# A graph network's third layer: edge messages split into three bf16 parts for the chunk sums

## The chip, the cores and the metric

The program runs on 1 core of one Trainium2 chip. The metric is the device time of one execution in microseconds; the time before is the median of 3 runs. The engines are PE (TensorE, with its weight loads shown apart as PEld), DVE (VectorE), ACT (ScalarE), POOL (GpSimd) and SP (SyncE); all of them run their own list of instructions and wait for each other through semaphores.

## The reference

Four graph layers run one after the other over the same 200000 edges, sorted by destination, and 6250 nodes of 64 features. Each layer normalizes `x`, applies relu and adds its result to `x`. The third layer (`L2` in the names) is the one that changes:

```
features = H[id_Xe[0]]
M_in = jnp.concatenate([features, Xe], axis=1)
Y = jax.nn.relu(M_in @ M_W.T + M_b)
Z = jax.ops.segment_sum(Y, id_Xe[1], num_segments=H.shape[0])
U_in = jnp.concatenate([H, Z], axis=1)
H_next = jax.nn.relu(U_in @ U_W.T + U_b)
```

`id_Xe` is the pair of source and destination of every edge, `Xe` has 64 features per edge. `Y` is the message of an edge, `Z` the sum of the messages that arrive at a node. All values are f32.

## The kernel before, in words

The edges are padded to 1568 chunks of 128. `layer2` first writes a node table `tab_l` (the node half of the message product, with the bias) to HBM, then `sum_chunks` runs the edge loop, then `combine_chunks` makes node sums out of the chunks' sums.

In `sum_chunks` eight chunks (G = 8) make a group, and two groups (`s` = 0 and 1) make a body; `steps` runs 98 bodies, `u` = 0 to 97, which alternate between `h` = 0 and `h` = 1. Two bodies belong to one block of 128 rows of the adjacency matrix, `A`, which this loop also transposes for the fourth layer, half a block in each body; that work is independent of the messages. A body does, on each engine and in this order:

- POOL (line 1149): for each group eight indirect DMAs, one per chunk, which fetch 128 rows of `tab_l` into `gl` by the indices in `ixs`. POOL waits for the indices and for the group's `t1` two bodies earlier.
- SP (lines 1041 to 1051): loads of `a`, of the indices, of the destinations `dall` (every partition holds the destinations of the whole group) and of the edge features `ea`, for bodies ahead.
- PE: the edge products of both groups into `pb` (line 1081, 16 matmuls in f32), 6 or 7 blocks of transposes of `a` into `pt` (line 1091, matmuls against a bf16 identity), and at last for each group eight products `pm = S^T msg` (line 1099), each of which waits for its group's messages.
- DVE, for each group: `S` (line 1063), a 128 x 128 matrix per chunk that is 1 where two edges of the chunk have the same destination, made by comparing `dall` with the column of destinations; then `t1 = pb + gl` (line 1069), once the gathers have landed.
- ACT: evictions of the transposes (line 1113), then for both groups `msg = relu(t1)` (line 1123), then for both groups the eviction of `pm` (line 1130) and its store (line 1132).

There are two buffers each of `pb` and `pm` (one per group) and four each of `S`, `gl`, `t1` and `msg`. The product with `S` and its f32 messages is this:

```
for j in range(G):
    mm = nc.tensor.matmul(pm[s][:, j, :], S[h * R + s][:, j, :], msg[h * R + s][:, j, :],
                          start=True, stop=True)
mm.then_inc(s_mm[s], 1)
```

A record of PE is a weight load or a pass; one f32 matmul leaves two records of either kind in the trace. The first layer's edge loop, `edge_loop` (lines 661 to 902), gathers in the same way on POOL and has its own operations on DVE; the prediction reads some of them.

Of the kernel before, what the change touches and what calls it, by code (L numbers as in the profile page):

```python
# [6 lines left out]
BF16 = mybir.dt.bfloat16  # L7
I32 = mybir.dt.int32
F16 = mybir.dt.float16
ALU = mybir.AluOpType  # L10
ACT = mybir.ActivationFunctionType
AX_X = mybir.AxisListType.X

P = 128
D = 64
# [5 lines left out]
G = 8  # L21
# [60 lines left out]
def wait_reuse(eng, sem, value):  # L82

    if not (isinstance(value, int) and value == 0):
        eng.wait_ge(sem, value)
# [40 lines left out]
def spread(ap, shape):  # L126
    return ap.to_broadcast(shape)
# [415 lines left out]
def edge_loop(nc, g):  # L543
# [9 lines left out]
    with Stage(nc, "att") as st:  # L553
# [7 lines left out]
        with Stage(nc, "attc") as sc:  # L561
# [35 lines left out]
        xe = [st.sb(f"xe{k}", [P, GQ, D]) for k in range(NQ)]  # L597
        S = [st.sb(f"S{s}", [P, GB, P]) for s in range(R)]
        gl = [st.sb(f"gl{s}", [P, GB, D]) for s in range(R)]
# [19 lines left out]
        s_S, s_pl, s_t1, s_L, s_LT, s_sub, s_exp, s_back, s_xb, s_exm, s_msg, s_sum, s_ev, s_top = (st.sem(k) for k in (  # L619
            "S", "pl", "t1", "L", "LT", "sub", "exp", "back", "xb", "exm", "msg", "sum", "ev", "top"))  # L620
        s_ends = st.sem("ends")
# [11 lines left out]
        with st.block() as block:  # L633
# [35 lines left out]
            def _(pe):  # L669
# [24 lines left out]
                def expand(t, j):  # L694
                    k = t % NQ
                    mm = nc.tensor.matmul(pl[k % 2][:, j * D:(j + 1) * D], S[t // NQ][:, k * GQ + j, :], xe[k][:, j, :],  # L696
                                          start=False, stop=j == GQ - 1, skip_group_check=True)
# [13 lines left out]
                def sums(b, s, q, js):  # L711
# [5 lines left out]
                    for j in js:  # L717
                        mm = nc.tensor.matmul(pm[:, j * W0:(j + 1) * W0], S[s][:, q * GQ + j, :],  # L718
                                              msg[:, q * GQ + j, :], start=True, stop=True)
# [36 lines left out]
            def _(dve):  # L756
                v = nc.vector

                def same(i, t):
                    s, k = divmod(t, NQ)  # L760
                    n = i * SL + t
                    if not known(n, SL):
                        dve.wait_ge(s_sum, n + (1 - SL))
                    dve.wait_ge(s_dall[k], i * (16 * R) + (16 * s + 16))
                    v.tensor_tensor(S[s][:, k * GQ:(k + 1) * GQ, :], dall[k][:, :, :],
                                    spread(dst[:, bass.ds(i * (R * GB) + t * GQ, GQ)].unsqueeze(2), [P, GQ, P]),
# [200 lines left out]
def sum_chunks(nc, g, name, wb):  # L967
# [3 lines left out]
    with Stage(nc, name) as st:  # L971
        R, RB = 2, 4
# [8 lines left out]
        ixs = [st.sb(f"ixs{s}", [P, G], I32) for s in range(RB)]  # L981
        dall = [st.sb(f"dall{s}", [P, G, P], I32) for s in range(RB)]
        ea = [st.sb(f"ea{s}", [D, G * P]) for s in range(RB)]
        S = [st.sb(f"S{s}", [P, G, P]) for s in range(RB)]
        gl = [st.sb(f"gl{s}", [P, G, D]) for s in range(RB)]
        t1 = [st.sb(f"t1{s}", [P, G, D]) for s in range(RB)]
        msg = [st.sb(f"msg{s}", [P, G, D]) for s in range(RB)]
        o = [st.sb(f"o{s}", [P, G, D]) for s in range(RB)]
        a = [st.sb(f"a{s}", [P, NP], BF16) for s in range(R)]
        at = [st.sb(f"at{s}", [P, NT, P], BF16) for s in range(R)]  # L990
        pb = [st.ps(f"pb{s}", [P, G, D]) for s in range(R)]
        pm = [st.ps(f"pm{s}", [P, G, D]) for s in range(R)]
        pt = [st.ps(f"pt{k}", [P, 512]) for k in range(TB)]
        s_c, s_k, s_one, s_go, s_tp, s_tv = (st.sem(k) for k in ("c", "k", "one", "go", "tp", "tv"))
        s_msg, s_mm, s_ev, s_a, s_st, s_mb, s_t1 = (
            [st.sem(f"{k}{s}") for s in range(R)] for k in ("msg", "mm", "ev", "a", "st", "mb", "t1"))
        s_da, s_S, s_out, s_ea, s_ix = ([st.sem(f"{k}{s}") for s in range(RB)] for k in ("da", "S", "out", "ea", "ix"))
        s_gl = [st.gather_sem(g, f"gl{s}") for s in range(RB)]

        def wait_earlier(eng, sem, u):  # L1000

            if not (isinstance(u, int) and u < 2):
                eng.wait_ge(sem, u - 1)
# [29 lines left out]
        with st.block() as block:  # L1033
# [21 lines left out]
            @block.vector  # L1055
            def _(dve):
                def body(u, dt, b, n, h):
                    for s in range(R):
                        c0 = u * (R * G) + s * G
                        q = h * R + s  # L1060
                        wait_earlier(dve, s_mm[s], u)
                        dve.wait_ge(s_da[q], dt * 16 + 16)
                        nc.vector.tensor_tensor(
                            S[q][:, :, :], dall[q][:, :, :],
                            spread(dst[:, bass.ds(c0, G)].unsqueeze(2), [P, G, P]), ALU.is_equal)\
                            .then_inc(s_S[q], 1)
                        dve.wait_ge(s_mb[s], u + 1)
                        dve.wait_ge(s_gl[q], dt * (16 * G) + 16 * G)
                        nc.vector.tensor_tensor(t1[q][:, :, :], pb[s][:, :, :], gl[q][:, :, :], ALU.add)\  # L1069
                            .then_inc(s_t1[s], 1)  # L1070

                steps(dve, body)

            @block.tensor
            def _(pe):
                def body(u, dt, b, n, h):
                    for s in range(R):
                        wait_reuse(pe, s_t1[s], u)
                        pe.wait_ge(s_ea[h * R + s], dt * 16 + 16)
                        for j in range(G):  # L1080
                            mm = nc.tensor.matmul(pb[s][:, j, :], ea[h * R + s][:, j * P:(j + 1) * P], wbs[:, :],  # L1081
                                                  start=True, stop=True)
                        mm.then_inc(s_mb[s], 1)
                    if h == 0:
                        pe.wait_ge(s_a[b], n * 16 + 16)
                    for k in halves[h]:
                        before = k - TB if k >= TB else max(j for j in range(NK) if j % TB == k % TB) - NK
                        if before >= 0 or not (isinstance(dt, int) and dt == 0):
                            pe.wait_ge(s_tv, dt * NK + (before + 1))
                        for m, q in enumerate(blocks[k]):  # L1090
                            mm = nc.tensor.matmul(pt[k % TB][:, m * P:(m + 1) * P], a[b][:, q * P:(q + 1) * P],  # L1091
                                                  eye[:, :], start=True, stop=True)
                        mm.then_inc(s_tp, 1)
                    for s in range(R):
                        wait_reuse(pe, s_ev[s], u)
                        pe.wait_ge(s_S[h * R + s], dt + 1)
                        pe.wait_ge(s_msg[s], u + 1)
                        for j in range(G):
                            mm = nc.tensor.matmul(pm[s][:, j, :], S[h * R + s][:, j, :], msg[h * R + s][:, j, :],  # L1099
                                                  start=True, stop=True)  # L1100
                        mm.then_inc(s_mm[s], 1)

                steps(pe, body)

            @block.scalar
            def _(act):
                def body(u, dt, b, n, h):
                    if h == 0:
                        wait_reuse(act, s_st[b], n * 16)
                    for k in halves[h]:  # L1110
                        r = blocks[k]
                        act.wait_ge(s_tp, dt * NK + (k + 1))
                        nc.scalar.activation(at[b][:, r[0]:r[-1] + 1, :],  # L1113
                                             pt[k % TB][:, 0:len(r) * P].rearrange("p (m e) -> p m e", e=P), ACT.Copy)\
                            .then_inc(s_tv, 1)
                    if h == 1:
                        act.wait_ge(s_tv, dt * NK + NK)
                        act.dma_start(g.AT[bass.ds(dt * P, P), :], at[b][:, :, :].rearrange("p t e -> p (t e)"))\
                            .then_inc(s_st[b], 16)
                    for s in range(R):  # L1120
                        wait_earlier(act, s_mm[s], u)
                        act.wait_ge(s_t1[s], u + 1)
                        nc.scalar.activation(msg[h * R + s][:, :, :], t1[h * R + s][:, :, :], ACT.Relu)\  # L1123
                            .then_inc(s_msg[s], 1)
                    for s in range(R):
                        c0 = u * (R * G) + s * G
                        q = h * R + s
                        wait_reuse(act, s_out[q], dt * 16)
                        act.wait_ge(s_mm[s], u + 1)
                        nc.scalar.activation(o[q][:, :, :], pm[s][:, :, :], ACT.Copy).then_inc(s_ev[s], 1)  # L1130
                        act.wait_ge(s_ev[s], u + 1)
                        act.dma_start(tot_rows(g, c0), o[q][:, :, :]).then_inc(s_out[q], 16)

                steps(act, body)
                for q in range(RB):
                    act.wait_ge(s_out[q], 16 * (NG // RB))
                act.wait_ge(s_st[0], 16 * (NT // R))
                act.wait_ge(s_st[1], 16 * (NT // R + 1))
# [983 lines left out]
```

## Time and profile before

| | us |
|---|---|
| median of 3 runs | 6809.6 |
| lowest and highest run | 6800.11, 6826.35 |
| the profiled execution's own time | 6803.89 |
| its span, first to last instruction | 6801.9 |
| PE busy | 5192.9 (76%) |
| DVE busy | 3022.8 (44%) |
| ACT busy | 1810.2 (27%) |
| POOL busy | 3849.7 (57%) |

The profile is of one execution. Its page gives the busy time of each engine over the whole span, then the same in 40 equal slices of 170 us, in which the stages can be told apart: the first layer's edge loop lies in the first half of the span, the second layer's products in the slices where the granted clock is full, and the third layer's edge loop from about 4097 to 6154 us. Durations of single operations, what each engine waited for and the order of events come from the trace behind the page. A group's mean holds all its instructions; "idle before" is the time that the engine stood still ahead of them, with what ended it.

### The profile page before, as it was taken

What the parts mean: (1) busy time and instruction counts of PE and PEld (TensorE: products, weight loads), DVE (VectorE), ACT (ScalarE), POOL (GpSimd) and SP (SyncE); (2) the same over time, 40 slices, a digit from 0 to 9 for tenths busy, and PEclk for the clock granted to TensorE, in tenths of its full rate; (3) what the DMA queues carried; (4) which work ended last, traced back from release to release, by engine and by line L of the source; (5) the groups of instructions that cost most, each with busy time, mean ns of one, the idle gap of its engine ahead of it and who ended that gap; (6) DMA issues with size and microseconds to landing.
All of it is one profiled execution on the core that took longest, in us unless ns stands there. A gap on an engine that the chain in (4) does not pass through costs nothing. (4 is left out here: it accounts for less than half of the span.)

```text
span 6801.9 us, 115596 instructions
## 1 busy us (share of the span) xinstructions
PE 5192.9 (76%) x35178; PEld 4429.3 (65%) x35178; DVE 3022.8 (44%) x3922; ACT 1810.2 (27%) x3844; POOL 3849.7 (57%) x3427
## 2 busy tenths in 40 slices
PE   0417888888888898883399976887877887872798
PEld 0315666666666666662399976777777777772798
DVE  2857777777777767773722121111111111112422
ACT  0004444454445544541000002222222222220000
POOL 2547777777777777774000006777777777774000
PEclk9657777777778877775699985555555555555898
DMA  9115555455455545542399956666666666661895
GB/s 361 32 49 144 140 142 141 135 145 142 133 141 149 147 133 139 145 131 58 124 367 362 369 181 204 203 202 201 205 204 203 205 206 206 203 188 48 324 386 226
DMA packets 666785, 1262.12 MB, mean 186 GB/s; under 512 B 175657, under 2 KB 475242, under 8 KB 640916
## 3 DMA queue, kind: packets, MB, share of 16 engines
q1 hardware_dynamic: 388724, 726.96, 31.4%
q10 hardware_dynamic: 168480, 416.21, 17.9%
q0 software_dynamic: 109184, 115.05, 9.0%
q14 instruction: 318, 2.61, 0.1%
q8 instruction: 79, 1.29, 0.1%
HBM read 924.66 MB, written 490.51 MB: 208 GB/s over the span
## 5 line engine op out<-in xcount | busy, mean ns | idle before, releaser
L661 POOL DMA_INDIRECT att_gl<-tab_l,att_ix x1568 | 1914.0, 1221 | 654.6 <-issue 468.3
L1149 POOL DMA_INDIRECT sum_gl<-tab_l,sum_ixs x1568 | 1567.0, 999 | 522.6 <-issue 477.5
L902 ACT ACTIVATE att_acc<-att_pc 128x392 bf16<-128x392 f32 x2352 | 1091.7, 496 | 1485.3 <-PE att_pc L680 1359.5
L677 PE MATMUL att_pc<-att_ohl,att_ohv 128*128 128x392 bf16 x2352 | 912.5, 388 | 217.7 <-DVE att_ohl L777 217.7
L680 PE MATMUL att_pc<-att_acc,att_ohv 128*128 128x392 bf16 x2352 | 903.4, 384 | 144.3 <-ACT att_acc L902 143.4
L1099 PE MATMUL sum_pm<-sum_msg,sum_S 128*128 128x64 f32 x3136 | 685.3, 409 | 414.1 <-ACT sum_msg L1123 414.1
L1099 PEld LDWEIGHTS sum_pm<-sum_msg,sum_S 128*128 128x128 f32 x3136 | 652.0, 316 | 454.1 <-issue 252.8
L1069 DVE TENSOR_TENSOR sum_t<-sum_pb,sum_gl 128x512 f32<-128x512 f32 x196 | 135.6, 692 | 1689.1 <-DMA sum_gl<-tab_l,sum_ixs 1689.1
L696 PEld LDWEIGHTS att_pl<-att_xe,att_S 128*128 128x128 f32 x3136 | 656.8, 235 | 191.7 <-issue 169.3
L1081 PE MATMUL sum_pb<-sum_wbs,sum_ea 64*128 64x64 f32 x3136 | 694.5, 419 | 26.1 <-DMA sum_ea<-in_ea64T 26.1
L1081 PEld LDWEIGHTS sum_pb<-sum_wbs,sum_ea 64*128 64x128 f32 x3136 | 676.1, 329 | 37.7 <-DMA sum_ea<-in_ea64T 26.3
L718 PE MATMUL att_pm<-att_msg,att_S 128*128 128x69 f32 x3136 | 623.6, 360 | 4.1 <-ACT att_o L891 2.7
L1715 PE MATMUL l_pn<-l_E,l_a 128*128 128x192 bf16 x7203 | 603.0, 246 | 12.0 <-DVE l_E L1586 12.0
L1715 PEld LDWEIGHTS l_pn<-l_E,l_a 128*128 128x128 bf16 x7203 | 595.4, 98 | 14.0 <-issue 12.2
L696 PE MATMUL att_pl<-att_xe,att_S 128*128 128x64 f32 x3136 | 594.5, 292 | 0.0
L718 PEld LDWEIGHTS att_pm<-att_msg,att_S 128*128 128x128 f32 x3136 | 583.4, 275 | 5.7 <-ACT att_o L891 3.5
L677 PEld LDWEIGHTS att_pc<-att_ohl,att_ohv 128*128 128x128 bf16 x2352 | 329.4, 140 | 349.1 <-DVE att_ohl L777 267.7
L680 PEld LDWEIGHTS att_pc<-att_acc,att_ohv 128*128 128x128 bf16 x2352 | 258.7, 110 | 446.7 <-ACT att_acc L902 358.1
L777 DVE TENSOR_TENSOR att_ohl<-att_c_lo,cnt_lo 128x2352 bf16<-128x2352 f16 x448 | 547.8, 1223 | 0.0
L229 POOL MEMSET tab_hT<- 1x6272 f32 x2 | 10.6, 5318 | 893.8 <-POOLq L219 893.8
L1113 ACT ACTIVATE sum_at<-sum_pt 128x512 bf16<-128x512 f32 (+1 forms) x637 | 306.7, 591 | 737.6 <-PE sum_pt L1091 737.6
L1950 PE MATMUL l_pn<-l_E,l_at 128*128 128x192 bf16 x4802 | 404.8, 248 | 57.2 <-DVE l_E L1586 57.2
(349 smaller groups left out, 5209.9 us busy)
## 6 DMA issues: line engine op xcount, KB each, us to landing
A<-att_acc SPq DMA_DIRECT2D x2352, 98.0 KB
l_a<-A SPq DMA_DIRECT2D x147, 1568.0 KB, 8.8
l_at<-AT SPq DMA_DIRECT2D x98, 1568.0 KB
att_dall<-in_dst ACTq DMA_DIRECT2D x224, 448.0 KB
sum_dall<-in_dst SPq DMA_DIRECT2D x196, 512.0 KB, 4.9
sum_a<-A SPq DMA_DIRECT2D x49, 1568.0 KB
AT<-sum_at ACTq DMA_DIRECT2D x49, 1568.0 KB, 5.4
tot<-att_o ACTq DMA_DIRECT2D x56, 1022.0 KB
```

Of the source, the lines that this page charges most:

```text
L661: nc.gpsimd.indirect_dma_start(out=gl[s][:, c, :], out_offset=None, in_=g.tab_l, in_offset=bass.IndirectOffsetOnAxis(ap=ix[s][:, c:c + 1], ...
L677: nc.tensor.matmul(pc[c][m % 2][:, 0:LO], ohv[c][h][:, m, :, 0], ohl[c][h][:, m // 2, :, m % 2], start=True, stop=False)
L680: nc.tensor.matmul(pc[c][m % 2][:, 0:LO], ohv[c][h][:, m, :, 1], acc[c][(at0[t] + m - 1) % CR][:, :], start=False, stop=True).then_inc(s_m ...
L696: mm = nc.tensor.matmul(pl[k % 2][:, j * D:(j + 1) * D], S[t // NQ][:, k * GQ + j, :], xe[k][:, j, :], start=False, stop=j == GQ - 1, skip ...
L718: mm = nc.tensor.matmul(pm[:, j * W0:(j + 1) * W0], S[s][:, q * GQ + j, :], msg[:, q * GQ + j, :], start=True, stop=True)
L777: v.tensor_tensor(ohl[c][h][:, 0:w // 2, :, :], spread(c_lo2[:, :, :].unsqueeze(1), [P, w // 2, LO, 2]), spread(g.lo[:, bass.ds(n0, w)].re ...
L902: nc.scalar.activation(acc[c][n % CR][:, :], pc[c][m % 2][:, 0:LO], ACT.Copy).then_inc(s_acc[c], 1)
L1081: mm = nc.tensor.matmul(pb[s][:, j, :], ea[h * R + s][:, j * P:(j + 1) * P], wbs[:, :], start=True, stop=True)
L1099: mm = nc.tensor.matmul(pm[s][:, j, :], S[h * R + s][:, j, :], msg[h * R + s][:, j, :], start=True, stop=True)
L1149: nc.gpsimd.indirect_dma_start(out=gl[q][:, j, :], out_offset=None, in_=g.tab_l, in_offset=bass.IndirectOffsetOnAxis(ap=ixs[q][:, j:j + 1] ...
L1715: mm = nc.tensor.matmul(pn[k][q // 2][:, q % 2 * 3 * D:(q % 2 + 1) * 3 * D], a[c][:, t, q * P:(q + 1) * P], E3[p % 2][:, c * PIECE + t, :] ...
L1950: mm = nc.tensor.matmul(pn[s][:, 0:3 * D], at[s][:, q * P:(q + 1) * P], E3[hop][:, q, :], start=(q == 0), stop=(q == NT - 1))
```

## The change

`S` is kept in bf16; its values are 0 and 1. The messages are kept as three bf16 parts that add up to the f32 message: ACT writes the relu rounded to bf16 (`high`), DVE subtracts it from the relu in f32 (into `t1`), ACT rounds the rest to bf16 (the middle part), and DVE subtracts that and writes the last part. PE makes three bf16 products per chunk into the same place of `pm`, in place of one f32 product. DVE's new operations stand at the end of the body, after both groups' `t1`. Four groups of semaphores are used where one was.

```diff
-        S = [st.sb(f"S{s}", [P, G, P]) for s in range(RB)]
+        S = [st.sb(f"S{s}", [P, G, P], BF16) for s in range(RB)]
...
-        msg = [st.sb(f"msg{s}", [P, G, D]) for s in range(RB)]
+        msg = [st.sb(f"msg{s}", [P, 3, G, D], BF16) for s in range(RB)]
...
                         nc.vector.tensor_tensor(t1[q][:, :, :], pb[s][:, :, :], gl[q][:, :, :], ALU.add)\
                             .then_inc(s_t1[s], 1)
+                    for s in range(R):
+                        q = h * R + s
+                        dve.wait_ge(s_high[s], u + 1)
+                        nc.vector.scalar_tensor_tensor(out=t1[q][:, :, :], in0=t1[q][:, :, :], scalar=0.0,
+                                                       in1=msg[q][:, 0, :, :], op0=ALU.max, op1=ALU.subtract)\
+                            .then_inc(s_rest[s], 1)
+                    for s in range(R):
+                        q = h * R + s
+                        dve.wait_ge(s_mid[s], u + 1)
+                        nc.vector.tensor_tensor(msg[q][:, 2, :, :], t1[q][:, :, :], msg[q][:, 1, :, :], ALU.subtract)\
+                            .then_inc(s_msg[s], 1)
...
                         for j in range(G):
-                            mm = nc.tensor.matmul(pm[s][:, j, :], S[h * R + s][:, j, :], msg[h * R + s][:, j, :],
-                                                  start=True, stop=True)
+                            for k in range(3):
+                                mm = nc.tensor.matmul(pm[s][:, j, :], S[h * R + s][:, j, :], msg[h * R + s][:, k, j, :],
+                                                      start=k == 0, stop=k == 2)
                         mm.then_inc(s_mm[s], 1)
...
                         act.wait_ge(s_t1[s], u + 1)
-                        nc.scalar.activation(msg[h * R + s][:, :, :], t1[h * R + s][:, :, :], ACT.Relu)\
-                            .then_inc(s_msg[s], 1)
+                        nc.scalar.activation(msg[h * R + s][:, 0, :, :], t1[h * R + s][:, :, :], ACT.Relu)\
+                            .then_inc(s_high[s], 1)
+                    for s in range(R):
+                        act.wait_ge(s_rest[s], u + 1)
+                        nc.scalar.activation(msg[h * R + s][:, 1, :, :], t1[h * R + s][:, :, :], ACT.Copy)\
+                            .then_inc(s_mid[s], 1)
```

On DVE, from the first `S` of one body to the second `t1` of the next, the order before (a digit behind a name is the buffer's number; `sum2_t10` is buffer 0 of `t1`):

```order
L1063 TENSOR_TENSOR sum2_S0<-sum2_dall0,sum2_dst 128x1024
L1069 TENSOR_TENSOR sum2_t10<-sum2_pb0,sum2_gl0 128x512
L1063 TENSOR_TENSOR sum2_S1<-sum2_dall1,sum2_dst 128x1024
L1069 TENSOR_TENSOR sum2_t11<-sum2_pb1,sum2_gl1 128x512
L1063 TENSOR_TENSOR sum2_S2<-sum2_dall2,sum2_dst 128x1024
L1069 TENSOR_TENSOR sum2_t12<-sum2_pb0,sum2_gl2 128x512
L1063 TENSOR_TENSOR sum2_S3<-sum2_dall3,sum2_dst 128x1024
L1069 TENSOR_TENSOR sum2_t13<-sum2_pb1,sum2_gl3 128x512
```

The same stretch on DVE in the change:

```order
L1065 TENSOR_TENSOR sum2_S0<-sum2_dall0,sum2_dst 128x1024
L1071 TENSOR_TENSOR sum2_t10<-sum2_pb0,sum2_gl0 128x512
L1065 TENSOR_TENSOR sum2_S1<-sum2_dall1,sum2_dst 128x1024
L1071 TENSOR_TENSOR sum2_t11<-sum2_pb1,sum2_gl1 128x512
L1076 SCALAR_TENSOR_TENSOR sum2_t10<-sum2_t10,sum2_msg0 128x512
L1076 SCALAR_TENSOR_TENSOR sum2_t11<-sum2_t11,sum2_msg1 128x512
L1082 TENSOR_TENSOR sum2_msg0<-sum2_t10,sum2_msg0 128x512
L1082 TENSOR_TENSOR sum2_msg1<-sum2_t11,sum2_msg1 128x512
L1065 TENSOR_TENSOR sum2_S2<-sum2_dall2,sum2_dst 128x1024
L1071 TENSOR_TENSOR sum2_t12<-sum2_pb0,sum2_gl2 128x512
```

Four operations now stand between a body's second `t1` and the next body's first `S`; the last part of the first group (`msg0`) is written behind the second group's `t1` and both remainders.

On ACT, from the relus of a body to the store of its second group's sums, in the change:

```order
L1137 ACTIVATE sum2_msg0<-sum2_t10 128x512
L1137 ACTIVATE sum2_msg1<-sum2_t11 128x512
L1141 ACTIVATE sum2_msg0<-sum2_t10 128x512
L1141 ACTIVATE sum2_msg1<-sum2_t11 128x512
L1148 ACTIVATE sum2_o0<-sum2_pm0 128x512
L1150 DMA tot64<-sum2_o0 128x512
L1148 ACTIVATE sum2_o1<-sum2_pm1 128x512
L1150 DMA tot64<-sum2_o1 128x512
```

The two rows of line 1141 are new; before, the two relus were followed by the evictions at once.

On PE, the end of one body and the start of the next, in the change:

```order
L1104 MATMUL sum2_pt1<-sum2_eye,sum2_a1 128x128 x4
L1104 MATMUL sum2_pt2<-sum2_eye,sum2_a1 128x128 x4
L1113 MATMUL sum2_pm0<-sum2_msg0,sum2_S0 128x64 x24
L1113 MATMUL sum2_pm1<-sum2_msg1,sum2_S1 128x64 x24
L1094 MATMUL sum2_pb0<-sum2_wbs,sum2_ea2 128x64 x8
L1094 MATMUL sum2_pb1<-sum2_wbs,sum2_ea3 128x64 x8
```

The place of the products `pm` is the same as before; each group's 8 matmuls have become 24.

## Rows read from the trace of the kernel before

**Rows 1.** The page: busy time by engine, and busy tenths in 40 slices.

```profile
PE 5192.9 (76%) x35178; PEld 4429.3 (65%) x35178; DVE 3022.8 (44%) x3922; ACT 1810.2 (27%) x3844; POOL 3849.7 (57%) x3427
...
DVE  2857777777777767773722121111111111112422
...
POOL 2547777777777777774000006777777777774000
PEclk9657777777778877775699985555555555555898
```

**Rows 2.** Groups by line, 4097 to 6160 us: busy us, mean ns | idle before, its end.

```profile
L1149 POOL DMA_INDIRECT sum_gl<-tab_l,sum_ixs x1568 | 1567.0, 999 | 522.6 <-issue 477.5 <-DMA sum_ixs<-in_src_cols 45.2
...
L1099 PE MATMUL sum_pm<-sum_msg,sum_S 128*128 128x64 f32 x3136 | 685.3, 409 | 414.1 <-ACT sum_msg L1123 414.1
...
L1113 ACT ACTIVATE sum_at<-sum_pt 128x512 bf16<-128x512 f32 (+1 forms) x637 | 306.7, 591 | 737.6 <-PE sum_pt L1091 737.6
L1091 PE MATMUL sum_pt<-sum_eye,sum_a 128*128 128x128 bf16 x2401 | 272.3, 312 | 0.0
...
L1063 DVE TENSOR_TENSOR sum_S<-sum_dall,sum_dst 128x1024 f32<-128x1024 int32 x196 | 238.5, 1217 | 11.2 <-DMA sum_dall<-in_dst 9.9
L1069 DVE TENSOR_TENSOR sum_t<-sum_pb,sum_gl 128x512 f32<-128x512 f32 x196 | 135.6, 692 | 1689.1 <-DMA sum_gl<-tab_l,sum_ixs 1689.1
```

**Rows 3.** The gathers into `gl`: min/median/max ns, first and last start.

```profile
L1149 POOL DMA_INDIRECT sum_gl<-tab_l,sum_ixs x1568: 940/945/1992, 4097.2 to 6140.8; - x196
```

**Rows 4.** Timeline, 5040 to 5043.5 us: start us, us, engine, line.

```profile
5040.16 0.94 POOL L1149 DMA_INDIRECT sum_gl<-tab_l,sum_ixs  x1 [0.30 <-issue]
5040.17 0.69 DVE L1069 TENSOR_TENSOR sum_t<-sum_pb,sum_gl 128x512 f32<-128x512 f32 x1 [6.13 <-DMA sum_gl<-tab_l,sum_ixs]
...
5040.78 1.21 DVE L1063 TENSOR_TENSOR sum_S<-sum_dall,sum_dst 128x1024 f32<-128x1024 int32 x1
5040.96 0.63 ACT L1123 ACTIVATE sum_msg<-sum_t 128x512 f32<-128x512 f32 x1 [4.12 <-DVE sum_t L1069]
...
5041.41 1.40 POOL L1149 DMA_INDIRECT sum_gl<-tab_l,sum_ixs  x1 [0.31 <-issue]
```

**Rows 5.** Timeline in the first layer's edge loop, 3001 to 3012 us.

```profile
3001.33 0.62 DVE L790 TENSOR_TENSOR att_t<-att_t,att_att 128x448 f32<-128x448 f32 x1
...
3001.53 1.25 POOL L661 DMA_INDIRECT att_gl<-tab_l,att_ix  x1 [0.30 <-issue]
...
3010.52 0.62 DVE L788 SCALAR_TENSOR_TENSOR att_t<-att_t 128x448 f32<-128x448 f32 x1
...
3010.63 1.33 POOL L661 DMA_INDIRECT att_gl<-tab_l,att_ix  x1 [0.30 <-issue]
```

**Rows 6.** DVE's groups by line and shape, whole span.

```profile
L788 DVE SCALAR_TENSOR_TENSOR att_t<-att_t 128x448 f32<-128x448 f32 x224 | 140.0, 625 | 7.7
...
L774 DVE TENSOR_TENSOR att_ohv<-att_c_row,cnt_vals 128x1024 bf16<-128x1024 f16 x168 | 115.0, 684 | 0.0
...
L1585 DVE TENSOR_TENSOR l_r<-l_r,l_E 128x448 f32<-128x448 f32 x35 | 21.9, 625 | 1.2
...
L1584 DVE CAST l_E<-l_r 128x448 bf16<-128x448 f32 x21 | 13.0, 620 | 0.7
```

**Rows 7.** Timeline of PE, 5025 to 5046 us.

```profile
5025.14 7.09 PE L1081 MATMUL sum_pb<-sum_wbs,sum_ea 64*128 64x64 f32 x32
5032.16 3.17 PE L1091 MATMUL sum_pt<-sum_eye,sum_a 128*128 128x128 bf16 x28
...
5041.73 3.65 PE L1099 MATMUL sum_pm<-sum_msg,sum_S 128*128 128x64 f32 x16 [1.16 <-ACT sum_msg L1123]
```

**Rows 8.** Timeline of the stage's end, 6148 to 6155 us.

```profile
6148.45 0.69 DVE L1069 TENSOR_TENSOR sum_t<-sum_pb,sum_gl 128x512 f32<-128x512 f32 x1 [13.82 <-DMA sum_gl<-tab_l,sum_ixs]
6149.24 0.63 ACT L1123 ACTIVATE sum_msg<-sum_t 128x512 f32<-128x512 f32 x1 [10.08 <-DVE sum_t L1069]
...
6150.01 3.65 PE L1099 MATMUL sum_pm<-sum_msg,sum_S 128*128 128x64 f32 x16 [7.12 <-ACT sum_msg L1123]
...
6153.76 0.60 ACT L1130 ACTIVATE sum_o<-sum_pm 128x512 f32<-128x512 f32 x1 [3.40 <-PE sum_pm L1099]
```

More of the change, by code:

```diff
@@ L994, in sum_chunks @@
         s_c, s_k, s_one, s_go, s_tp, s_tv = (st.sem(k) for k in ("c", "k", "one", "go", "tp", "tv"))
-        s_msg, s_mm, s_ev, s_a, s_st, s_mb, s_t1 = (
-            [st.sem(f"{k}{s}") for s in range(R)] for k in ("msg", "mm", "ev", "a", "st", "mb", "t1"))
+        s_high, s_rest, s_mid, s_msg, s_mm, s_ev, s_a, s_st, s_mb, s_t1 = (
+            [st.sem(f"{k}{s}") for s in range(R)]
+            for k in ("high", "rest", "mid", "msg", "mm", "ev", "a", "st", "mb", "t1"))
         s_da, s_S, s_out, s_ea, s_ix = ([st.sem(f"{k}{s}") for s in range(RB)] for k in ("da", "S", "out", "ea", "ix"))
```

## The prediction

> **What bounds the kernel now.** I read the page first, then the stretch in which the changed loop runs, then that stretch's engines one by one. The page's busy shares [rows 1] name no engine for the whole program: PE has 76%, but the share is a mean over stages. The slices show that the third layer's edge loop (slices 25 to 36) is a stage of its own: POOL busy at six or seven tenths in every slice, DVE at one, and the granted TensorE clock near 0.5, which is its 1.2 GHz level.
>
> The groups of that stretch [rows 2] show who sets the pace. POOL issues 1568 gathers there, from 4097.2 to 6140.8 us [rows 3]; the median one takes 0.945 us, and 477.5 us of idle time "issue", 0.305 us each, lie between them. 1568 x (0.945 + 0.305) = 1960 us, and the busy total of 1567.0 us is 1567.0 - 1568 x 0.945 = 85 us more than the median gives. Together that is 2045 us, the whole distance from first gather to last. So POOL never waits for another engine's result there, while DVE waits 1689.1 us for the landing of gathers, and PE waits for ScalarE's messages [rows 2]. What PE, ACT or DVE gain or lose counts only where it makes POOL's 1568 gathers longer or overruns a body (16 gathers, 20.9 us).
>
> Where do POOL's 85 us come from? [rows 4] show one of the late gathers: the one at 5041.41 takes 1.40 us and ends at 42.81, which is 0.82 us after the end of the `S` compare (5040.78 + 1.21 = 5041.99). An undisturbed gather ends 0.82 us after a point 0.12 us past its start. So a gather reads something 0.12 us in, and where VectorE is then inside `S`, it is held to the end of `S`. The gather at 5040.16 reads inside `t1` (5040.17 to 40.86) and takes 0.94: no hold. `S` reads two SBUF tiles, `t1` one SBUF tile and one of PSUM. In the first layer [rows 5] operations on two SBUF inputs hold too: the product of line 790 ends at 3001.95 and its gather at 3002.78, the scalar_tensor_tensor of line 788 ends at 3011.14 and its gather at 3011.96, 0.82 to 0.83 us later again. The 196 `S` cost POOL 85 / 196 = 0.43 us each.
>
> **The change, part by part.**
>
> *Four new VectorE operations per body*, 98 bodies. Each reads two SBUF tiles (`t1` and a bf16 part). Duration: `t1`, with as many elements, takes 0.692 us, and a subtraction that mixes f32 and bf16 takes 625 ns for 448 elements, exactly as an all-f32 one [rows 2, 6]. So 0.69 each. They stand behind the second `t1` of a body, ahead of the next body's first `S`. I lay them out from the start of that `t1`, with the distances of [rows 4]: ACT starts 0.79 after it and works 0.63; an operation that waits for nobody starts 0.61 after a 0.69 one; a hand-over between engines takes 0.10 (DVE to ACT) and I take 0.08 from ACT to DVE, which no row shows (0.03 to 0.14, the ACT to PE distance, bound it).
>
> - first remainder 0.61 to 1.30; second remainder, after ACT's rounding ends at 1.42, 1.50 to 2.19
> - first third part 2.11 to 2.80; second one, after ACT's middle part (2.29 to 2.92), 3.00 to 3.69
> - next `S`, from 3.61 to 4.82; before, it stood at 0.61 to 1.82
>
> Gathers read at 0.11, 1.36, 2.61 on this scale. Before: 1.36 is held to 1.82, 0.46 lost. After: 1.36 falls in the gap, 2.61 is held to 2.80, the next (1.25 later, 4.05) to 4.82: 0.19 + 0.77 = 0.96 lost. Net 0.50 us. With other phases the answer is the same as long as the last held gather leaves with `S`: `S` ends 3.00 us later, POOL fits two gathers of 1.25 us in between and loses the rest, 3.00 - 2.50 = 0.50. 97 bodies have a next `S`: 97 x 0.50 = **49 us**. With the hand-overs at their ends the delay of `S` is 2.9 to 3.3 us, so 39 to 78 us. The second `S` of a body stands alone as before; its phase may move. At a random phase a 1.21 us operation holds 1.21 x 1.21 / (2 x 1.25) = 0.59 us against 0.43 now, so up to 15 us more, and I take 0.
>
> The Trainium skill's page "SBUF — State Buffer" (§ Who interferes with whom) says that a DVE instruction with two SBUF inputs contends with a GpSimd instruction that reads SBUF, and this trace agrees: 0.46 us at 5041.41. The same section infers from another measurement that tensor_tensor leaves descriptor generation alone; by that the new operations would be free and the sum 3 us, and the rows on `S` speak against it.
>
> *`S` in bf16.* Same elements, same int32 input: 1.21 us as before. A cast of 448 f32 elements into bf16 takes 620 ns, as long as an f32 operation of that size [rows 6], so a narrower output alone saves nothing. Cost 0.
>
> *The product of the messages.* 16 f32 products become 48 bf16 ones. Eight f32 ones stand as 16 records in 3.65 us [rows 7]. For a bf16 product with a 128x128 weight load the nearest row is the transposes, 28 in 3.17 us, 0.113 each, with twice the columns; so 24 take 2.7 us and PE gains 0.9 us per half body. The bound from the other side is 0.228, one f32 record of the same 64 columns. Gain for the end: 0, POOL hides it.
>
> *The first half's product waits longer.* Before, it started when its own eight gathers had landed; now its third part stands behind the body's second `t1` in VectorE's order. PE then does after that `t1`: wait to 2.94 (2.80 plus 0.14), both products 5.4, next body's edge products 7.09 [rows 7], its transposes, 24.5 on average (2401 / 98, [rows 2]), 24.5 x 0.113 = 2.8: 18.2 of 20.9 us. Cover left: 2.7 us. Above 2.7 / 48 + 0.113 = 0.17 us per product it would be gone. POOL's own wait is for `t1` two bodies back, and SP's loads wait for landings, `S` and edge products two bodies back: none comes near.
>
> *ACT* gets a 0.63 us copy per half behind the relu; it is idle 737.6 us for transposes alone [rows 2]. Cost 0 beyond the delays above.
>
> *The tail.* After the last `t1` (start 6148.45) the old chain is relu, product, eviction, whose last starts at 6153.76 [rows 8], 5.31 later. New: PE starts at 2.94, two products of 2.7 run back to back, the eviction starts at about 8.4. **3 us** more.
>
> Sum: 49 + 3 = 52 us on the profiled execution's 6803.9 (span 6801.9), 6856; the median of the three runs lies 5.7 above that execution, so **6860**.
>
> **The rivals.**
> - *No hold from the new operations* (something else in `S` holds, its size or its int32 input). Then only the tail is left: 6813. For it: no row shows an operation with a bf16 second input beside gathers. Against: lines 788 and 790, f32 and smaller, hold to 0.01 us. 13%.
> - *PE becomes the bound.* At the f32 record's 0.228 per product a body needs 2.94 + 10.9 + 7.09 + 2.8 = 23.8 us, 2.9 more than POOL's: 98 x 2.9 = 284, 7094. It decides at 0.17 us per product. Against: the transposes' 0.113 with twice the columns. 5%.
> - *Faster: `S` with bf16 output runs two elements a step*, as the first layer's f16 compares do (1024 elements in 684 ns [rows 6]). In the block the last hold falls from 0.77 to 0.24 (4.05 to 3.61 + 0.68), 0.43 in all against 0.46 before; the second `S` loses 0.68 x 0.68 / (2 x 1.25) = 0.19 instead of 0.43. So 98 x (0.03 + 0.24) = 26 us gained, 3 lost at the tail: 6787, and below 6776 only at lucky phases. It decides at an `S` of some 0.9 us, from which the block costs more than the second `S` gives. Against: those compares have 16-bit inputs, `S` has 32-bit ones, and the cast row. 5%.
>
> **How the numbers follow.** The forecast keeps 74%; its own range is 6849 (39 us) to 6906 (78 + 15 + 3). 3% is for what I have not seen. The range 6810 to 6900 takes in the no-hold case and leaves out PE's, the faster one and the forecast's last few us. A measurement here can tell 0.5% (34 us) from no change. Slower by more: 78% (most of the forecast, PE's case); within: 19% (no hold, most of the fast compare's case, the forecast's low end); faster: 3%.
>
> **What would show it.** In the new profile: POOL's gathers still 1568, median 0.945, mean up from 999 ns to about 1030; the long ones end 0.82 us after a remainder, a third part or `S`; `S` still 1.21 us; the product's 24 in about 2.7 us; DVE still waiting for landings most of the time. It is wrong if gathers under the new operations take 0.94, if POOL starts to wait for `t1`, or if PE no longer waits for messages.

## The result, and the profile of the changed kernel

| | us |
|---|---|
| before, median of 32 runs | 6795.65 (6732.43 to 6826.35) |
| changed, median of 32 runs | 6831.05 (6779.38 to 6875.36) |
| ratio | 1.0058, 95% interval 1.0039 to 1.0077 |
| changed kernel's profiled execution | 6754.7, span 6752.9 |

The change makes the kernel slower by 0.58%, 39 us of 6796 (27 to 52 by the interval). The ratio is that of the means of the 32 runs; the medians lie 35 us apart. The profiled execution of the changed kernel lies 49 us below that of before, though its runs are slower on the whole. The gathers of the third layer tell why: they start at 4009.4 us where they started at 4097.2 [rows 3], so 88 us were gained ahead of the changed loop, in code that is the same. In the first layer's edge loop POOL waited 71 us for VectorE's messages (line 814) where it had waited 174, at a granted clock of 0.80 against 0.77 (515 to 3070 us); what made the clock differ, no run here shows. What the change does is therefore read inside the loop.

The gathers into `gl` in the changed kernel (min/median/max ns, first and last start):

```profile
L1167 POOL DMA_INDIRECT sum_gl<-tab_l,sum_ixs x1568: 940/944/1933, 4009.4 to 6091.2; - x196
```

Groups by line of the changed kernel, 4009 to 6106 us (busy us, mean ns | idle before, what ended it):

```profile
L1167 POOL DMA_INDIRECT sum_gl<-tab_l,sum_ixs x1568 | 1605.1, 1024 | 523.0 <-issue 477.4 <-DMA sum_ixs<-in_src_cols 45.6
...
L1113 PE MATMUL sum_pm<-sum_msg,sum_S 128*128 128x64 bf16 x4704 | 268.6, 242 | 953.0 <-DVE sum_msg L1082 953.0
...
L1065 DVE TENSOR_TENSOR sum_S<-sum_dall,sum_dst 128x1024 bf16<-128x1024 int32 x196 | 238.6, 1218 | 9.5 <-DMA sum_dall<-in_dst 9.5
L1071 DVE TENSOR_TENSOR sum_t<-sum_pb,sum_gl 128x512 f32<-128x512 f32 x196 | 135.5, 692 | 1455.2 <-DMA sum_gl<-tab_l,sum_ixs 1455.2
L1082 DVE TENSOR_TENSOR sum_msg<-sum_t,sum_msg 128x512 bf16<-128x512 f32 x196 | 134.9, 688 | 9.2
```

POOL's row carries the whole result. Its busy time and its issue time add up to the gathers' stretch: 1605.1 + 477.4 = 2082.5 us, against 1567.0 + 477.5 = 2044.5 before [rows 2]. The stretch is 38 us longer, and all of it is in the busy time. With 0.944 us for an undisturbed gather, 1605.1 - 1568 x 0.944 = 125 us are spent held, against 87 before. PE's products have shrunk from 685.3 us to 268.6, and nothing came of it: it waits 953 us for messages.

One body of the changed kernel, timeline (start us, us, engine, line):

```profile
5008.44 0.69 DVE L1071 TENSOR_TENSOR sum_t<-sum_pb,sum_gl 128x512 f32<-128x512 f32 x1 [6.08 <-DMA sum_gl<-tab_l,sum_ixs]
5008.47 0.94 POOL L1167 DMA_INDIRECT sum_gl<-tab_l,sum_ixs  x1 [0.30 <-issue]
5009.04 0.68 DVE L1076 SCALAR_TENSOR_TENSOR sum_t<-sum_t,sum_msg 128x512 f32<-128x512 f32 x1
5009.22 0.63 ACT L1137 ACTIVATE sum_msg<-sum_t 128x512 bf16<-128x512 f32 x1 [3.80 <-DVE sum_t L1071]
5009.72 0.94 POOL L1167 DMA_INDIRECT sum_gl<-tab_l,sum_ixs  x1 [0.30 <-issue]
...
5009.89 0.69 DVE L1076 SCALAR_TENSOR_TENSOR sum_t<-sum_t,sum_msg 128x512 f32<-128x512 f32 x1 [0.16 <-ACT sum_msg L1137]
5010.49 1.47 DVE L1082 TENSOR_TENSOR sum_msg<-sum_t,sum_msg 128x512 bf16<-128x512 f32 x2
5010.61 0.63 ACT L1141 ACTIVATE sum_msg<-sum_t 128x512 bf16<-128x512 f32 x1 [0.22 <-DVE sum_t L1076]
5010.96 1.03 POOL L1167 DMA_INDIRECT sum_gl<-tab_l,sum_ixs  x1 [0.30 <-issue]
...
5011.23 2.74 PE L1113 MATMUL sum_pm<-sum_msg,sum_S 128*128 128x64 bf16 x48 [7.33 <-DVE sum_msg L1082]
5011.88 1.22 DVE L1065 TENSOR_TENSOR sum_S<-sum_dall,sum_dst 128x1024 bf16<-128x1024 int32 x1
5012.30 1.62 POOL L1167 DMA_INDIRECT sum_gl<-tab_l,sum_ixs  x1 [0.30 <-issue]
```

Read it from the second `t1`, 5008.44, as zero. The gather at 5009.72 reads at 1.41, between the remainders (0.60 to 1.28 and 1.45 to 2.14), and is free; the one at 5010.96 reads at 2.65 and is held to the end of the first third part (2.05 to 2.74; its row above holds both third parts); the one at 5012.30 ends at 5013.92, which is 0.82 after the end of `S` (5011.88 + 1.22 = 5013.10), and lost 0.68. `S` starts 3.44 after `t1`, in nearly every body (0.61 before).

Counting every held gather by the operation that ends 0.82 us before it, the first `S` of a body, the remainders and the third parts hold 40.0 + 18.7 + 13.2 = 72 us where the first `S` alone held 40; the second `S` holds 53 where it held 47. Of the 97 `S` that follow the new operations, 59 hold a gather (96 before). In the other 38 cases the second third part holds the last one, to 0.06 to 0.08 us behind the start of `S`, and the gather after it reads when `S` is over.

The end of the stage in the changed kernel:

```profile
6099.07 0.69 DVE L1071 TENSOR_TENSOR sum_t<-sum_pb,sum_gl 128x512 f32<-128x512 f32 x1 [13.95 <-DMA sum_gl<-tab_l,sum_ixs]
...
6101.87 2.74 PE L1113 MATMUL sum_pm<-sum_msg,sum_S 128*128 128x64 bf16 x48 [17.44 <-DVE sum_msg L1082]
...
6104.71 0.60 ACT L1148 ACTIVATE sum_o<-sum_pm 128x512 f32<-128x512 f32 x1 [0.68 <-PE sum_pm L1113]
```

From the last `t1` to the last eviction's start it takes 5.64 us, against 5.31 before [rows 8].

### The profile page after: what moved, and what is told of

It reads as the page before. It is cut to its first block and busy times, and to the rows that moved or that the text cites. A ratio compares the mean times of both kernels' runs of the same rounds, so it can differ in the third digit from the quotient of the medians.

```text
span 6752.9 us, 119326 instructions
## 1 busy us (share of the span) xinstructions
PE 4599.9 (68%) x36746; PEld 3873.3 (57%) x36746; DVE 3271.8 (48%) x4314; ACT 1928.2 (29%) x4040; POOL 3906.8 (58%) x3427
## 5 line engine op out<-in xcount | busy, mean ns | idle before, releaser
L1167 POOL DMA_INDIRECT sum_gl<-tab_l,sum_ixs x1568 | 1605.1, 1024 | 523.0 <-issue 477.4
L677 PE MATMUL att_pc<-att_ohl,att_ohv 128*128 128x392 bf16 x2352 | 883.6, 376 | 221.3 <-DVE att_ohl L777 221.1
L680 PE MATMUL att_pc<-att_acc,att_ohv 128*128 128x392 bf16 x2352 | 876.3, 373 | 146.4 <-ACT att_acc L902 146.4
L1113 PE MATMUL sum_pm<-sum_msg,sum_S 128*128 128x64 bf16 x4704 | 268.6, 242 | 953.0 <-DVE sum_msg L1082 953.0
L1113 PEld LDWEIGHTS sum_pm<-sum_msg,sum_S 128*128 128x128 bf16 x4704 | 253.3, 131 | 977.4 <-DVE sum_msg L1082 919.0
L696 PEld LDWEIGHTS att_pl<-att_xe,att_S 128*128 128x128 f32 x3136 | 629.3, 226 | 178.6 <-issue 153.8
L1094 PE MATMUL sum_pb<-sum_wbs,sum_ea 64*128 64x64 f32 x3136 | 613.6, 383 | 25.9 <-DMA sum_ea<-in_ea64T 25.9
L1094 PEld LDWEIGHTS sum_pb<-sum_wbs,sum_ea 64*128 64x128 f32 x3136 | 596.1, 294 | 34.8 <-DMA sum_ea<-in_ea64T 26.1
L718 PE MATMUL att_pm<-att_msg,att_S 128*128 128x69 f32 x3136 | 587.4, 344 | 4.4 <-ACT att_o L891 2.7
L718 PEld LDWEIGHTS att_pm<-att_msg,att_S 128*128 128x128 f32 x3136 | 547.5, 260 | 7.0 <-ACT att_o L891 3.4
```

The source lines that it names most:

```text
L677: nc.tensor.matmul(pc[c][m % 2][:, 0:LO], ohv[c][h][:, m, :, 0], ohl[c][h][:, m // 2, :, m % 2], start=True, stop=False)
L680: nc.tensor.matmul(pc[c][m % 2][:, 0:LO], ohv[c][h][:, m, :, 1], acc[c][(at0[t] + m - 1) % CR][:, :], start=False, stop=True).then_inc(s_m ...
L1167: nc.gpsimd.indirect_dma_start(out=gl[q][:, j, :], out_offset=None, in_=g.tab_l, in_offset=bass.IndirectOffsetOnAxis(ap=ixs[q][:, j:j + 1] ...
```

## The experiments

**The theory**: an operation on VectorE with two SBUF inputs holds a gather that reads while it runs. The four new ones hold some, and above all they move the end of the next body's first `S`; POOL fits whole gathers of 1.25 us into that delay and loses the rest. The expectations speak of a walk: the time of a gather's first read after a body's second `t1` is taken from a trace, the reads are put every 1.25 us on the axis of VectorE's operations, and a read that falls into an operation with two SBUF inputs waits for its end. **Rivals**: the bf16 `S` or the threefold product costs the time; any VectorE work slows POOL; each operation simply adds its own share.

Whole runs of one and the same kernel spread over more than 90 us, so the gathers' stretch (busy plus issue time in POOL's row, of one traced execution each) decides, and the ratio stands beside it. "Held" is busy time less 1568 x 0.944.

| kernel | stretch us | held us | ratio to before, interval |
|---|---|---|---|
| before | 2044.5 | 87 | 1 |
| changed | 2082.5 | 125 | 1.0058, 1.0039 to 1.0077 |
| PE's part alone | 2046.6 | 89 | 1.0034, 1.0002 to 1.0066 |
| `t1` in PSUM | 2071.5 | 114 | 1.0039, 1.0010 to 1.0069 |
| before, destinations in PSUM | 1957.2 | 0 | 0.9848, 0.9812 to 0.9883 |
| changed, both in PSUM | 1960.8 | 3 | 0.9839, 0.9808 to 0.9869 |
| one operation more | 2050.8 | 93 | 1.0006, 0.9970 to 1.0041 |
| two more | 2086.1 | 128 | 1.0041, 1.0010 to 1.0072 |
| three more | 2046.8 | 89 | one run: 6813.28 against 6814.56 |
| four more | 2075.2 | 118 | one run: 6874.09 against 6814.56 |

### PE's part alone

```diff
-                    for s in range(R):
-                        q = h * R + s
-                        dve.wait_ge(s_high[s], u + 1)
...
-                        nc.scalar.activation(msg[h * R + s][:, 1, :, :], t1[h * R + s][:, :, :], ACT.Copy)\
-                            .then_inc(s_mid[s], 1)
...
-                                mm = nc.tensor.matmul(pm[s][:, j, :], S[h * R + s][:, j, :], msg[h * R + s][:, k, j, :],
+                                mm = nc.tensor.matmul(pm[s][:, j, :], S[h * R + s][:, j, :], msg[h * R + s][:, 0, j, :],
```

Expected: 

> The changed kernel without the middle and last parts: VectorE's four new operations per body and ACT's two copies are left out, PE multiplies the high part three times (so the sums hold the rounded messages three times over). S stays bf16, PE still makes 48 bf16 products per body. Theory (gathers are held by VectorE operations with two SBUF inputs, and the four new ones put the end of the next body's first S 2.84 us later): the gathers' stretch, first start to last end, goes back from 2083 to 2044 us (within 6), what they are held from 126 to 88; time against the kernel before 0.998 to 1.002. Rival (the bf16 S or the threefold products cost the time): the stretch stays at 2083, time at 1.006.

POOL's group in this kernel:

```profile
L1152 POOL DMA_INDIRECT sum_gl<-tab_l,sum_ixs x1568 | 1569.3, 1001 | 522.8 <-issue 477.3 <-DMA sum_ixs<-in_src_cols 45.5
```

1569.3 + 477.3 = 2046.6 us, 2 more than before. The bf16 `S` and the 48 products cost the loop next to nothing; its loss hangs on VectorE's four operations and ACT's copies. The ratio, 1.0034, came out above what was expected (0.998 to 1.002 lies partly in its interval); the loop does not explain that, and the cause stays open.

### t1 kept in PSUM

```diff
-                        nc.vector.tensor_tensor(t1[q][:, :, :], pb[s][:, :, :], gl[q][:, :, :], ALU.add)\
+                        nc.vector.tensor_tensor(pb[s][:, :, :], pb[s][:, :, :], gl[q][:, :, :], ALU.add)\
...
-                        nc.vector.scalar_tensor_tensor(out=t1[q][:, :, :], in0=t1[q][:, :, :], scalar=0.0,
+                        nc.vector.scalar_tensor_tensor(out=pb[s][:, :, :], in0=pb[s][:, :, :], scalar=0.0,
...
-                        nc.vector.tensor_tensor(msg[q][:, 2, :, :], t1[q][:, :, :], msg[q][:, 1, :, :], ALU.subtract)\
+                        nc.vector.tensor_tensor(msg[q][:, 2, :, :], pb[s][:, :, :], msg[q][:, 1, :, :], ALU.subtract)\
```

ACT's relu and copy read `pb` as well.

Expected: 

> The changed kernel with t1 kept in place in PSUM (in pb), so that the four new operations have one SBUF input each; same count, order and length. Theory: no gather under a new operation is longer than 0.95 us (now 145 of them are, 32 us). But S still ends 2.84 us later, so a gather meets it at another phase; walking the measured landings through the new layout gives 60 us for the first S of a body (now 40, before 40) and 47 to 58 for the second: 107 to 118 held in all, a stretch of 2064 to 2076. Rival (each operation costs its own hold, and these add up): 32 us less than now, at most 94 held, a stretch of 2051 or below. Second rival (any VectorE work slows POOL): 2083, with long gathers under the new operations.

A body of this kernel, timeline of VectorE and POOL:

```profile
5016.29 0.70 DVE L1071 TENSOR_TENSOR sum_pb<-sum_pb,sum_gl 128x512 f32<-128x512 f32 x1 [6.23 <-DMA sum_gl<-tab_l,sum_ixs]
5016.90 1.51 DVE L1076 SCALAR_TENSOR_TENSOR sum_pb<-sum_pb,sum_msg 128x512 f32<-128x512 f32 x2
...
5017.42 0.94 POOL L1167 DMA_INDIRECT sum_gl<-tab_l,sum_ixs  x1 [0.30 <-issue]
5018.32 1.45 DVE L1082 TENSOR_TENSOR sum_msg<-sum_pb,sum_msg 128x512 bf16<-128x512 f32 x2
...
5018.67 0.94 POOL L1167 DMA_INDIRECT sum_gl<-tab_l,sum_ixs  x1 [0.30 <-issue]
...
5019.68 1.22 DVE L1065 TENSOR_TENSOR sum_S<-sum_dall,sum_dst 128x1024 bf16<-128x1024 int32 x1
5019.92 1.79 POOL L1167 DMA_INDIRECT sum_gl<-tab_l,sum_ixs  x1 [0.30 <-issue]
```

The gathers at 5017.42 and 5018.67 read inside the new operations and take 0.94: with one input in PSUM these hold nothing, and no gather of the run is held by one. But `S`, almost as late as in the changed kernel (3.39 behind `t1`, 3.44 there), now catches the third gather 0.37 us behind its own start: 1.79. All 114 us held here are `S`, 55 by the first of a body and 59 by the second, and the stretch of 2071.5 lies within the 2064 to 2076 expected. VectorE's work is the same, so it is not its work as such that slows POOL. Taking the holds away where they happen gave back 11 us of 38, not the 32 that these operations held: the loss moves to `S`.

### The destinations in PSUM, in the kernel before

```diff
-        KB, TB = 4, 4
+        KB, TB = 4, 3
...
+        pd = st.ps("pd", [P, 2, 256])
...
+                    nc.vector.tensor_copy(pd[:, h, 0:R * G], dst[:, bass.ds(u * (R * G), R * G)]).then_inc(s_d, 1)
+                    dve.wait_ge(s_d, u + 1)
...
-                            spread(dst[:, bass.ds(c0, G)].unsqueeze(2), [P, G, P]), ALU.is_equal)\
+                            spread(pd[:, h, s * G:(s + 1) * G].unsqueeze(2), [P, G, P]), ALU.is_equal)\
```

Expected: 

> The kernel before, with the 16 destinations of a body copied into PSUM by VectorE, so that S reads one SBUF and one PSUM tile; the transposes get three PSUM buffers instead of four to make room. Theory: no gather is held; the stretch is 1568 x 1.2495 = 1959 us (to 1968), 85 less than before; time 0.986 to 0.990 of the kernel before, if PE's body, some 18.1 us of the 20.0 that are then left, does not become the bound. Rival (S holds by its length or its int32 input): held 88, stretch 2044, time 1.00.

A stretch of its timeline, VectorE and POOL:

```profile
5024.11 0.69 DVE L1072 TENSOR_TENSOR sum_t<-sum_pb,sum_gl 128x512 f32<-128x512 f32 x1 [9.48 <-DMA sum_gl<-tab_l,sum_ixs]
5024.72 1.21 DVE L1066 TENSOR_TENSOR sum_S<-sum_dall,sum_pd 128x1024 f32<-128x1024 int32 x1
5025.35 0.94 POOL L1152 DMA_INDIRECT sum_gl<-tab_l,sum_ixs  x1 [0.30 <-issue]
```

Its groups by line, POOL's gathers and VectorE's `t1`:

```profile
L1152 POOL DMA_INDIRECT sum_gl<-tab_l,sum_ixs x1568 | 1479.6, 944 | 525.4 <-issue 477.6 <-DMA sum_ixs<-in_src_cols 47.8
...
L1072 DVE TENSOR_TENSOR sum_t<-sum_pb,sum_gl 128x512 f32<-128x512 f32 x196 | 135.5, 691 | 1578.9 <-DMA sum_gl<-tab_l,sum_ixs 1265.9 <-PE sum_pb L1084 313.0
```

`S` has the same elements, types and length (1.21 us), and the gather at 5025.35 reads in the middle of it and takes 0.94. The second SBUF input is what held, not the size, the types or the length of `S`. The mean gather is 944 ns, nothing is held, and the stretch of 1957 us is the 1959 that 1568 x 1.2495 gives. At 0.985 this is faster than the kernel before, with the whole interval below 1. The time fell by some 103 us and the loop by 87, which the interval (80 to 128) takes in; the 0.986 to 0.990 expected lies partly in it.

### Both in PSUM, in the changed kernel

The two edits above together.

Expected: 

> The changed kernel with both: t1 in PSUM and the destinations in PSUM, so no VectorE operation of the loop has two SBUF inputs. Theory: no gather is held, stretch 1959 to 1964 us, 121 less than the changed kernel and 83 less than the kernel before; time 0.986 to 0.990 of the kernel before, and PE has more room than in the run that changes the kernel before alone. Rival (each hold has another cause than the second SBUF input): 2083 and 1.006.

The same two groups:

```profile
L1170 POOL DMA_INDIRECT sum_gl<-tab_l,sum_ixs x1568 | 1482.9, 946 | 523.5 <-issue 477.9 <-DMA sum_ixs<-in_src_cols 45.6
...
L1074 DVE TENSOR_TENSOR sum_pb<-sum_pb,sum_gl 128x512 f32<-128x512 f32 x196 | 137.1, 700 | 1312.2 <-DMA sum_gl<-tab_l,sum_ixs 1234.0 <-PE sum_pb L1097 78.2
```

1482.9 + 477.9 = 1960.8 us, 122 less than the changed kernel. Two kernels with and without the split, once nothing holds the gathers, take the same time (0.9839 and 0.9848, the intervals overlap; the 0.986 to 0.990 expected lies partly in both). Of the change only its SBUF inputs cost anything, and its lighter product buys nothing here. The new room on PE was seen: VectorE's `t1` waited 78 us for edge products instead of 313 in the kernel of the run above, but POOL does not wait for either.

### One and two more operations

```diff
+        junk = [st.sb(f"junk{s}", [P, G, D]) for s in range(R)]
...
+                    nc.vector.tensor_tensor(junk[0][:, :, :], t1[h * R + 0][:, :, :], t1[h * R + 0][:, :, :], ALU.add)
+                    nc.vector.tensor_tensor(junk[1][:, :, :], t1[h * R + 1][:, :, :], t1[h * R + 1][:, :, :], ALU.add)
```

The first run has the first of the two additions only.

Expected of one: 

> The changed kernel with one more VectorE operation per body behind the four: an addition of t1 to itself (two SBUF inputs, 512 elements) into a tile that nobody reads. The end of the next body's first S moves another 0.61 us, to 3.45 us later than in the kernel before. Theory (the loss is what is left of that delay after whole gathers of 1.25 us): walking the changed kernel's measured landings through the new layout gives 64 us for the block up to the first S (now 72) and 47 to 58 for the second S, 111 to 122 held, a stretch of 2068 to 2079, so a little LESS than the changed kernel's 2083. Rival (each operation adds its share; four cost 32 to 38 us): 8 to 10 us more, a stretch of 2091 to 2093.

Expected of two: 

> The same with two such operations, one on each group's t1. The first S of a body ends 4.06 us later than in the kernel before. Theory: the block up to the first S holds 117 us, the second S 47 to 58, together 164 to 175, a stretch of 2121 to 2132, some 50 more than with one operation. Rival (each operation adds its share): 16 to 20 us over the changed kernel, 2099 to 2103.

POOL's group with one, then with two:

```profile
L1169 POOL DMA_INDIRECT sum_gl<-tab_l,sum_ixs x1568 | 1573.2, 1003 | 525.5 <-issue 477.6 <-DMA sum_ixs<-in_src_cols 47.8
```

```profile
L1170 POOL DMA_INDIRECT sum_gl<-tab_l,sum_ixs x1568 | 1608.5, 1026 | 523.1 <-issue 477.6 <-DMA sum_ixs<-in_src_cols 45.5
```

A useless operation more made the loop 32 us shorter (2050.8 against 2082.5), and a second one made it 35 longer again. These are one traced execution each; the whole runs go the same way (1.0006 and 1.0041, against 1.0058). Shares that add up are out: they wanted 2091 and 2099. The direction is the theory's, both sizes are not: 2068 to 2079 and 2121 to 2132 were expected. For the first, the landings fell otherwise than in the run whose landings were used; walked over its own landings, its block gives 45 us, as measured. For the second, 38 of 97 bodies lost some 1.1 us less than the walk said. In all of them the gather reads shortly after `S` starts and is not held. In the kernel before, the changed one, PE's part alone and these two together, none of the 114 that read within 0.16 us of an operation's start was held, and 131 of the 132 that read 0.16 to 0.30 us after it were. A gather reads 0.13 us in, so it is held only if the operation started 0.03 us or more ahead of the gather itself: the first to start goes first. With that the walk gives 70 us for the block, as measured (69.9).

### Three and four more

Expected of three: 

> The changed kernel with three more VectorE operations per body behind the four (additions with two SBUF inputs of 512 elements, into tiles that nobody reads). The walk is mended by what the run with two of them showed: an operation holds a gather only from 0.16 us after its own start on, counted at the gather's read. Walk, over the landings measured in four earlier runs: the block up to the first S of a body holds 45 to 63 us, no more than with one (45) or two (70) operations; with 47 to 58 for the second S 92 to 121 held, a stretch of 2050 to 2079. Rival (each operation adds its share): 24 to 30 us over the changed kernel's 2083, 2107 to 2113.

Expected of four: 

> The same with four such operations. Walk, over the same landings: the block up to the first S holds 89 to 113 us, a jump of some 45 from three operations to four; with the second S 136 to 171 held, a stretch of 2095 to 2130. Rival (each operation adds its share): 8 to 10 us more than with three.

POOL's group with three, then with four:

```profile
L1171 POOL DMA_INDIRECT sum_gl<-tab_l,sum_ixs x1568 | 1569.2, 1001 | 525.5 <-issue 477.6 <-DMA sum_ixs<-in_src_cols 47.9
```

```profile
L1172 POOL DMA_INDIRECT sum_gl<-tab_l,sum_ixs x1568 | 1597.9, 1019 | 522.5 <-issue 477.3 <-DMA sum_ixs<-in_src_cols 45.2
```

Three gave a stretch of 2046.8 us, with 44 us in the block: less than two, as the mended walk had it, and far from the 2107 of added shares; both lie just under the expected ranges. Four gave 2075.2 with 66 in the block, where 2095 to 2130 and 89 to 113 were expected: up again, but by 22 instead of 45. A body of the kernel with four, timeline of VectorE and POOL:

```profile
5201.79 0.94 POOL L1172 DMA_INDIRECT sum_gl<-tab_l,sum_ixs  x1 [0.30 <-issue]
5201.79 0.72 DVE L1087 TENSOR_TENSOR sum_junk<-sum_t 128x512 f32<-128x512 f32 x1
5202.43 0.68 DVE L1088 TENSOR_TENSOR sum_junk<-sum_t 128x512 f32<-128x512 f32 x1
5203.04 0.94 POOL L1172 DMA_INDIRECT sum_gl<-tab_l,sum_ixs  x1 [0.30 <-issue]
5203.04 1.25 DVE L1066 TENSOR_TENSOR sum_S<-sum_dall,sum_dst 128x1024 bf16<-128x1024 int32 x1
```

The gather and the addition start together, the gather goes through, and the addition takes 0.72 instead of 0.68; so does the next pair, where `S` takes 1.25 instead of 1.22. The lengthened addition puts `S` 0.04 us later, and that brings it to the gather's own start, where the walk had it 0.03 ahead and holding. This reading was made after the run. The traces bear out the lengthening: of the two-input operations of this loop, the 127 that started within 0.02 us of a gather's start (57 of them with three more, 61 with four) are 0.02 to 0.04 us longer than usual, and of the 3256 that started 0.04 us or more into a gather none is longer by more than 0.01. At such ties hundredths of a microsecond decide 1 us, and the walk does not foretell them; walked over the operations' measured times, it gives 65 us for the block with four.

The up and down has a plain reason. Two additions move `S` by 1.20 to 1.25 us, almost one gather period, so none, two and four leave `S` at nearly the same phase, and one and three at another. With none, two and four more the first `S` holds a gather in 59, 60 and 58 of 97 bodies; with one and three in 6, as a gather reads within 0.16 us of its start, or just ahead of it, and the next one when it is over. There the delay less whole gathers would be 0.9 us a body, about 90 us against the kernel before, and the block grew by about 5: that rule needs a last held gather that leaves with `S`, and only the walk gives the time without it.

## Why the prediction was right, and where its sizes were off

- **POOL sets the pace of the loop, PE and ACT are covered**: right. The stretch grew by 38 us, all of it gather time, and PE's part alone left it at 2046.6.
- **The four new operations hold, and `S` ends later**: right in kind, shown by the operations' inputs alone (PSUM in, no hold). The term was 49 us, with 39 to 78 as its bounds, and measured 32 (72 less 40). The step that missed is the price of the hand-overs in the chain from the relu to the last third part. From the relu's end (5009.85) to the second remainder it is 0.04 us where 0.08 was taken, from that remainder's end (5010.58) to ACT's copy (5010.61) 0.03 where 0.10 was taken, and from the copy to the last third part (5011.24 to 5011.27) 0.03 where 0.08 was taken. So `S` comes 2.84 us later, not 3.00, and 97 x (2.84 - 2.50) is 33. Because whole gathers are taken off, 0.16 us of delay were a third of the term. Walked over the landings of the kernel before, with the edge of 0.16 us, the forecast's distances hold 88 us in the block and the measured ones 73: the hand-overs make 15 of the 17 us that are missing. The prediction's condition, that the last held gather leaves with `S`, held in 59 of the 97 bodies. On the changed kernel's own landings the walk gives 71 us for the new layout and 34 for the old one, 37 apart, so it is partly luck that 33 comes so near 32.
- **The second `S`**: taken as 0 with a bound of 15, measured 6 (53 less 47).
- **The bf16 `S`**: 1218 ns, as forecast.
- **The product**: taken as 0.113 us each from the transposes, measured 2.74 / 48 = 0.057. The row was the wrong neighbour: it moves 128 columns per weight load, the products 64, and a transpose took twice as long. It changed nothing in the loop, but it shrank the **tail** from the forecast 3 us to 5.64 - 5.31 = 0.3.
- **The sum**: 52 us forecast, 38 + 0.3 measured in the loop and its tail, 39 between the means of the runs. The measured 6831 lies within 6810 to 6900, but below the forecast's own 6849 to 6906. Of the 29 us to the forecast of 6860, 14 are its base: the median before was 6809.6 in three runs and 6795.65 in 32.
- **The rivals**: "no hold" fell with the timeline of the changed kernel; "PE becomes the bound" and "`S` runs two elements a step" fell with 0.057 us per product and 1.22 us per `S`.

The Trainium skill's page "SBUF — State Buffer" (§ SBUF: two separate sides) says of the port pair that VectorE shares with GpSimd that whichever starts first, a VectorE operation with two SBUF inputs or a GpSimd one that reads SBUF, gets it for its whole instruction, and that the other one waits. The runs agree for the gather, which waits for the operation's end (an operation 0.03 us ahead is enough), and not for VectorE: an operation that starts together with a gather of 0.94 us is lengthened by 0.02 to 0.04 us, and one that starts 0.04 us or more into it is not. The inference that the prediction cites from § Who interferes with whom, that tensor_tensor leaves descriptor generation alone, does not free these indirect DMAs: `S`, a tensor_tensor, cost them 87 us in the kernel before, and nothing once one of its inputs stood in PSUM. Whether a held gather waits to read its indices or to write its descriptors, no run here shows.

## What to carry to other kernels

Where gathers on GpSimd set the pace, count VectorE's operations by how many of their inputs lie in SBUF before counting their time: moving one small operand of `S` into PSUM was worth 1.5%. What such operations cost is not their sum: most of a delay is taken up by whole gathers. Lay them out on one time axis with the gathers' reads, and expect an answer that rises and falls with the phase, here by over 30 us for one operation. And judge a change in one stage by that stage when other stages move the total by more than the change does.

## What had not been expected of the hardware

- Adding one VectorE operation with two SBUF inputs per body shortened the gathers' stretch by 32 us; 0, 1, 2, 3 and 4 of them gave 2082.5, 2050.8, 2086.1, 2046.8 and 2075.2 us, in one traced execution each.
- The hold has a sharp edge: of the gathers in five kernels, none of the 114 that read within 0.16 us of an operation's start was held, and 131 of the 132 that read 0.16 to 0.30 us after it were.
- The hold is one-sided: a gather waited up to 1.05 us for an operation of VectorE, an operation at most 0.04 us for a gather.
- A bf16 product with a 128x128 weight load and 64 columns takes 0.057 us in a loop whose granted clock is 0.55 in the mean, so mostly at the 1.2 GHz level; a transpose of 128 columns takes twice that.
